# A four-part graph network: the one-hot rows of the adjacency compared with column numbers held in PSUM, eight early batches of scatters instead of five, and the loop of edge gathers written out

### What does this kernel compute?

```python
# 3125 nodes x 64 features, 103125 edges sorted by dst; src, dst are node numbers
h = relu(layernorm(x)); x = x + sage(h)        # sums and means of h[src] per dst, and edge_attr_16 of each node's last edge
h = relu(layernorm(x)); x = x + gcn(h)         # normalised sums of h[src] per dst
h = relu(layernorm(x)); x = x + mean_layers(h) # three rounds of means over h[src], a matrix product after each
h = relu(layernorm(x))
z = concat([h[src], h[dst], edge_attr_32])     # the edge network, for each of the 103125 edges
m = segment_sum(sigmoid(z @ W_f + b_f) * softplus(z @ W_s + b_s), src)
x = x + h + batchnorm(m)
```

### Which lines change?

A 16-bit copy of the 800 column numbers is written to PSUM once, and VectorE's comparisons for the adjacency (`still_row`, `late_row`) read that copy in the place of the one in SBUF. ScalarE's two rows of a window (`aside_row`) stay as they are. Eight batches of 13 scatters are issued ahead of the gather of the last edges' rows, in the place of five. The loop of the edge gathers on GpSimd becomes 208 written-out groups, without the increment of `s_go`, for which nothing waits.

```diff
-EARLY = 5
+EARLY = 8
...
+        column_no = bank(5, MOV // 2).bitcast(i16)
...
             def gather(i, k):
                 pool.wait_ge(s_pay[k % 4], (i + k // 4) * 16 + 16)
                 pool.wait_ge(s_add, i * 4 + (k + 3))
-                pool.sem_inc(s_go, 1)
                 for c in range(4):
                     at = pay_of(k % 4)[:, c, PAYLOAD - 1:PAYLOAD].bitcast(i32)
                     g.indirect_dma_start(out=pair_of("gq", k % 2, 512)[:, P * c:P * (c + 1)], out_offset=None,
                                          in_=table_q, in_offset=bass.IndirectOffsetOnAxis(ap=at, axis=0)
                                          ).then_inc(s_g[k % 2], 16)
 
-            with pool.Fori(0, FOURS // 4) as i:
-                for k in range(4):
-                    gather(i, k)
-            for k in range(FOURS % 4):
-                gather(FOURS // 4, k)
+            for n in range(FOURS):
+                gather(n // 4, n % 4)
...
             link(dve.tensor_scalar(bank(7).bitcast(i32), B["iota_at"].bitcast(i32), 0, None, ALU.logical_shift_right))
+            link(dve.tensor_scalar(bank(5, MOV // 2).bitcast(i32), B["iota"].bitcast(i32), 0, None, ALU.logical_shift_right))
...
             def still_row(w, first, c, k):
                 v.wait_ge(s_chunk, w * PLAIN + (k + 1))
-                dve.tensor_scalar(oh_mv[:, k % RING, :], B["iota"], B["key_mv"][:, chunk_of(first, c)], None,
+                dve.tensor_scalar(oh_mv[:, k % RING, :], column_no, B["key_mv"][:, chunk_of(first, c)], None,
                                   ALU.is_equal).then_inc(s_oh, 1)
...
             def late_row(first, j, a):
-                dve.tensor_scalar(oh_mv[:, RING + a, :], B["iota"], B["key_mv"][:, chunk_of(first, j * 2 + (STILL + a))],
+                dve.tensor_scalar(oh_mv[:, RING + a, :], column_no, B["key_mv"][:, chunk_of(first, j * 2 + (STILL + a))],
                                   None, ALU.is_equal).then_inc(s_late, 1)
```

### What did one profiled run look like?

One profiled execution on the slowest core, in us unless ns is written; L12 is line 12 of the kernel. 1 busy time (PEld: TensorE's weight loads), 2 busy tenths in 40 slices (PEclk: granted clock), 3 DMA queues, 4 the chain that ended last, 5 costly groups with the idle time before them and its releaser, 6 DMA issues.

```text
span 2295.7 us, 44174 instructions
## 1 busy us (share of the span) xinstructions
PE 1808.9 (79%) x11566; PEld 1351.6 (59%) x11567; DVE 1275.0 (56%) x3170; ACT 1279.9 (56%) x2327; POOL 1659.1 (72%) x1707
## 2 busy tenths in 40 slices
PE   1640788888869899999608888888889888998885
PEld 1540455555535555555506777777777777777774
DVE  8999899999973533113404444444444444444444
ACT  3113799999951010000306777767677776767763
POOL 1747777777777777777777777777777777777772
PEclk8555899999989999999557777777777777777775
DMA  9111101111111111111113222223222222222224
GB/s 294 29 33 53 22 21 26 28 28 26 27 39 30 26 30 27 30 26 30 26 51 64 67 64 66 67 65 67 64 66 65 66 66 65 67 64 67 66 65 39
DMA packets 199380, 121.74 MB, mean 53 GB/s; under 512 B 146943, under 2 KB 184687, under 8 KB 199284
## 3 DMA queue, kind: packets, MB, share of 16 engines
q0 software_dynamic: 54416, 72.15, 12.9%
q1 hardware_dynamic: 141652, 47.64, 9.6%
q10 hardware_dynamic: 3216, 0.82, 0.2%
HBM read 89.52 MB, written 30.95 MB: 52 GB/s over the span
## 4 chain that ended last, share of the span: by engine, by line
POOL 61%; issue 31%; DVE 5%; DMA 1%; PE 1%; POOLq 0%; DVEq 0%; ACT 0%
POOL table_e L380 33%; POOL adj L411 26%; DMA adj<-table_q,adj 1%; POOL ecat L395 1%; POOL adj L388 1%; DVE adj L551 1%; DVE adj L507 1%; DVE adj L509 0%; DVE ps L807 0%; DVE adj L452 0%; PE ps L1055 0%; DVE adj L565 0%; DVE last_pair L571 0%; POOLq L415 0%; DVEq L560 0%
## 5 line engine op out<-in xcount | busy, mean ns | idle before, releaser
L380 POOL DMA_INDIRECT table_e<-payload,edge_at x806 | 812.9, 1009 | 293.8 <-issue 245.4
L411 POOL DMA_INDIRECT adj<-table_q,adj x832 | 785.1, 944 | 271.8 <-issue 261.4
L1089 PE MATMUL ps<-arena 128*128 128x416 bf16 (+1 forms) x1960 | 358.4, 338 | 159.1 <-DVE arena L609 95.5
L1275 PE MATMUL ps<-adj 68*128 68x256 f32 x832 | 378.9, 547 | 98.0 <-ACT adj L1000 95.9
L1089 PEld LDWEIGHTS ps<-arena 128*128 128x128 bf16 x1960 | 251.6, 136 | 265.6 <-issue 115.0
L807 DVE TENSOR_TENSOR ps<-ps,adj 128x512 f32<-128x512 f32 x208 | 145.5, 700 | 339.9 <-DMA adj<-table_q,adj 335.6
L1278 PEld LDWEIGHTS ps<-adj 128*128 128x128 bf16 x2496 | 239.9, 124 | 104.4 <-issue 56.1
L1289 PEld LDWEIGHTS ps<-adj 128*128 128x128 f32 x1664 | 271.0, 246 | 38.3 <-issue 34.6
L1289 PE MATMUL ps<-adj 128*128 128x64 f32 x1664 | 279.0, 325 | 11.8 <-DVE adj L828 6.1
L1278 PE MATMUL ps<-adj 128*128 x2496 | 282.1, 267 | 0.0
L609 DVE TENSOR_SCALAR arena<-arena 128x800 bf16<-128x800 int16 x588 | 228.8, 430 | 28.4 <-issue 16.7
(11 more groups left out here) (224 smaller groups left out, 2473.0 us busy)
## 6 DMA issues: line engine op xcount, KB each, us to landing
table_e<-arena SPq DMA_DIRECT2D x1, 14144.0 KB, 47.3
adj<-table_e SPq DMA_DIRECT2D x208, 68.0 KB
payload<-in_edges SPq DMA_DIRECT2D x62, 221.0 KB
adj<-table_q,adj POOLq DMA_INDIRECT x832
table_e<-payload,edge_at POOLq DMA_INDIRECT x806
table_q<-adj SPq DMA_DIRECT2D x6, 256.0 KB, 3.8
arena<-in_x ACTq DMA_DIRECT2D x1, 800.0 KB, 4.9
out_x<-arena SPq DMA_DIRECT2D x1, 448.0 KB
```

Of the source, the lines that this page charges most:

```text
L380: g.indirect_dma_start(out=table_e, out_offset=bass.IndirectOffsetOnAxis(ap=at, axis=0), in_=payload[:, b, c, :], in_offset=None).then_inc ...
L411: g.indirect_dma_start(out=pair_of("gq", k % 2, 512)[:, P * c:P * (c + 1)], out_offset=None, in_=table_q, in_offset=bass.IndirectOffsetOnA ...
L1089: last = mm(adj_acc(b, h), low, oh_mv[:, slot, WIN * lo:WIN * hi], start=start, stop=stop)
L1275: mm(bank(4 + 3 * b)[:, P * c:P * (c + 2)], pair_of("et", b, 2 * P)[0:2 * PAYLOAD, P * (c // 2):P * (c // 2 + 1)], w_edge, start=True, sto ...
```

### How fast was the old version?

| What | Value |
|---|---|
| time before, median of 3 runs (lowest to highest) | 2293.09 us (2291.81 to 2297.7) |
| profiled execution: its time, its span | 2297.53 us, 2295.7 us |
| busy share of TensorE, VectorE, ScalarE, GpSimd | 79%, 56%, 56%, 72% |
| chain that ended last: L380 (scatters), L411 (gathers), issue | 33%, 26%, 31% |
| scatters L380 | 806, busy 812.9 us, mean 1009 ns |
| gathers L411 | 832, busy 785.1 us, mean 944 ns |

### Did it help?

Change in run time: +2.8%.

The changed kernel takes 2358.88 us (median of 4 runs, 2357.11 to 2359.48) against 2292.77 (4 runs) for the kernel before: a ratio of 1.0283, 95% interval 1.0265 to 1.0300, slower by 66 us. The profiled execution took 2359.12 us with a span of 2357.3 us.

A forecast was written before the change was run, and what follows sets the result against it. GpSimd's indirect DMAs were taken as the bound; the adjacency path, 94 to 144 us later, passes its 70.60 us slack by 24 to 73, less 13 for gathers: 11 to 60 slower, 2328 us, range 2265 to 2385.

The forecast's parts named there:

- the later begin: Adjacency's start: the last edges' rows come 27 us later, half hidden behind VectorE's ranking, so 14 us more.
- Which path sets the end: Start of last stage: GpSimd's indirect DMAs set it; the adjacency path, with 70.60 us slack, passes that by 24 to 73.
- What a row from PSUM costs: VectorE's 800-column adjacency rows: 566 ns from PSUM against 430 from SBUF; a column as scalar may add 60.
- the windows: Adjacency: eight rows at 0.14 to 0.20 us more make windows 5.1 to 5.6 us; 98 grow by 80 to 130 us.
- The scatters moved ahead: GpSimd before the adjacency: 39 scatters fill 21.96 us of idle time; the last edges' rows come 27 us later.
- The shorter scatters: GpSimd in the adjacency: 1.26 us per scatter instead of 1.33, some 25 us over the stage's 426.
- The gathers written out: GpSimd's last stage: seven gaps like the 2.17 us one belong to the loop; writing it out saves 13 us.
- the likeliest case: Whole kernel: 2328 us, with slower given 0.75, faster 0.17 and same 0.08.

### Why was the prediction right about the outcome, and where its sum went wrong?

**The main cause.** The change makes the adjacency the path that starts the last stage. A one-hot row of 800 columns went from 430 to 619 ns when its column numbers came from PSUM, 0.54 us each back to back. VectorE, which makes eight of them in a window, went from 93% to 100% busy and overtook ScalarE as the limit. The adjacency, from ScalarE's first row to its load behind the last window, went from 425.8 us (238.55 to 664.32) to 539.3 (254.75 to 794.03): 98 windows of 5.50 us in the place of 4.34. With the later begin it ended 129.7 us later. VectorE had waited 70.60 us for GpSimd before the last stage, so 59.1 us came through. That comparison put in alone, with all else as before, cost 46.6 us (2342.41 against 2295.82), which shows that it carries most of the loss. The other 16.5 us (2358.88 against 2342.41) come with the early batches: the adjacency begins 15.0 us later than with the comparison alone (254.75 against 239.76).

The two ends of the adjacency in the kernel before, with three of VectorE's rows in between, and its two ends in the changed kernel:

```profile
238.55 0.96 ACT L908 ACTIVATE arena<-arena 128x800 bf16<-128x800 int16 x1 [25.69 <-PEq L1085]
...
441.14 1.09 DVE L609 TENSOR_SCALAR arena<-arena 128x800 bf16<-128x800 int16 x3
...
664.32 0.43 ACTq L930 DMA_DIRECT2D arena<-in_x  x1
```

```profile
254.75 0.96 ACT L907 ACTIVATE arena<-arena 128x800 bf16<-128x800 int16 x1 [12.78 <-PEq L1084]
...
794.03 0.43 ACTq L929 DMA_DIRECT2D arena<-in_x  x1
```

**Which path sets the end: right.** The prediction took GpSimd's chain as the bound of the kernel before and the 70.60 us wait as the other path's slack. Both held. With only two of the eight rows compared against PSUM, and the rest of the change kept, the kernel took 2263.47 us, 32 us faster than before: within the slack, what GpSimd saves comes through. Beyond it, in the changed kernel, GpSimd's earlier finish only became its own wait of 87.72 us.

**What a row from PSUM costs: right, at the upper end.** It was worked out as 566 ns from two other comparisons against PSUM (1024 elements in 681 ns, 400 in 356), or about 626 if the scalar column adds its 60. Those two comparisons don't show the 60; the trace of the kernel before does, roughly, with 368 ns for 806 elements against a constant and 430 for 800 against a column. The trace after shows 619 ns. "VectorE: DVE Perf Modes" in the Trainium skill, section "Why PSUM operands drop a tier", says that an operand in PSUM leaves VectorE at most its mode of two elements a cycle on one port. The traces agree: the slope between those two comparisons is 0.52 ns per element, and the rows from SBUF had been faster than that slope alone allows: three in a row took 1.09 us, where 2400 elements at that slope are 1.25. By the prediction's own sum, 0.20 us more for a row made the windows grow by 130 us in all; they grew by 113.5, to 5.50 us each where 5.6 was forecast.

**The scatters moved ahead: right, and of two signs.** Three batches more fill the 21.96 us in which GpSimd had waited for the last pairs. Put in alone they make the kernel 20.9 us faster. They also delay the gathers of the last edges' rows, so the adjacency begins 16.2 us later; 14 were forecast. Behind the slower rows that delay is on the path and the filled wait isn't: the changed kernel is 16.5 us slower than the kernel with the PSUM comparison alone. These two also differ in the written-out gathers, which alone changed nothing (below). So the same edit takes 21 us off or adds some 16, by which path ends last.

**The shorter scatters: right, somewhat undersized, and worth nothing here.** A scatter in the adjacency fell from 1.03 to 0.95 us. Together with the early batches that ended GpSimd's scatters at 1146.7 us, and it then stood still for 87.72 us. The kernel with the slower rows but without the early batches has the shorter scatters too (mean 970 ns over all 806; 1009 before). They ended 33.3 us earlier than before (1169.6 against 1202.9), where some 25 were forecast (23 by the prediction's own periods of 1.33 and 1.26 us), and the kernel took 2342.41 us. With two of the eight rows from PSUM, where GpSimd still ends last, the mean is 991 ns (1001 with the early batches alone), and that kernel is 11.5 us faster than the one with the early batches alone. "SBUF — State Buffer" in the Trainium skill, section "Who interferes with whom", says that VectorE's two-port modes hold a port pair which it shares with GpSimd, so that the later of the two waits. The traces agree as far as they reach: scatters beside rows from PSUM take 0.95 us, and 0.96 early in the kernel before, where VectorE compares with other numbers in PSUM; beside rows from SBUF they take 1.03. Which ports they wait for, no run here shows.

**The gathers written out: this step failed.** The prediction laid seven gaps of about 2.1 us among the last stage's gathers to their loop, since the written-out scatters had none, and took 13 us off the sum. That was the wrong reading of the gaps. Written out alone, the gathers left the time as it was (2294.04 against 2295.82 us, ratio 0.9985 to 1.0004), and the seven gaps stand at the same distance of some 141.6 us. What makes them stays open: no wait that the profile shows ends them.

**A cost that was not in the sum.** From VectorE's first step behind the node products to the end of the kernel the changed kernel lost another 2.5 us (59.1 us later at that step, 61.6 at the end of the span). TensorE's clock at that start fits it, though no run isolates it. In the kernel before the last stage began with its products at 0.70 us for two. In the changed kernel they took 1.22 us, with a granted clock of 0.50, its 1.2 GHz level, from 1275 to 1300 us. With the PSUM comparison alone the first two took 1.22 us as well, but the granted clock was 1.00 again from 1265 to 1290 us, and only 0.4 us was lost (44.0 at the step, 44.4 at the end). TensorE's idle time ahead does not tell the two starts apart: it was 75.49 us in the kernel before, and 67.96 us with the gathers written out alone, where the first two products took 1.22 us.

```profile
1216.14 0.70 PE L1275 MATMUL ps<-adj 68*128 68x256 f32 x2 [0.94 <-ACT adj L1000]
```

```profile
1275.25 1.22 PE L1274 MATMUL ps<-adj 68*128 68x256 f32 x2 [0.94 <-ACT adj L999]
```

```profile
1275.00:1300.00 25.00, 22.79 (x117) 18.18 (x118) 8.94 (x23) 14.35 (x29) 14.14 (x15) 0.50 0.21 49
```

The first of these lines is of the kernel before, the other two are of the changed kernel. The pair of products is the same, and the row of busy times has the granted clock as the number before the last two. The sum had ended at 11 to 60 us; the measured 66 lie just above it and 31 us above the likeliest case, inside the range. Of the 31, 13 are the gathers, 8.5 the windows (113.5 against the middle of 80 and 130), 2 the later begin and 2.5 this start; most of what is left is that the profiled run of the kernel before, from which the sum was read, took 4.8 us more than its median (2297.53 against 2292.77).

### What carries over to other kernels?

Before an engine is made slower in favour of another, read the wait where their two paths meet: it is the slack, and the saving counts only while the loss stays below it. Here 70.60 us of slack hid a delay of 20 us and not one of 130, so the same change with a smaller dose of the slower comparison (two rows of eight) turned 66 us lost into 32 us won. An engine that is 93% busy in a stage, next to a partner at 98%, has no room for instructions that take nearly half as long again (430 to 619 ns). What an edit is worth alone (21 us saved by the early batches) may change its sign beside another.

### What did the runs show that was not expected?

Seven gaps of 2.0 to 2.4 us came some 141.5 to 142.1 us apart in GpSimd's gathers in each of the six kernels, in a loop or written out, and never in their 806 scatters. And the chain that ended last in the changed kernel names ScalarE and TensorE in the adjacency (L907 and L910, L1088), though ScalarE is busy 80% there and VectorE 100%: which engine is the limit of a stage is better read from the busy time in that stage.
